# Down product one step later, row addresses read in two parts, one inverse root moved to GpSimd

**Trace summary.** One profiled execution on the slowest core, in us unless ns is written; L12 is line 12 of the kernel. 1 busy time (PEld: TensorE's weight loads), 2 busy tenths in 40 slices (PEclk: granted clock), 3 DMA queues, 4 the chain that ended last, 5 costly groups with the idle time before them and its releaser, 6 DMA issues.

```text
span 227.3 us, 7270 instructions
## 1 busy us (share of the span) xinstructions
PE 169.3 (74%) x2347; PEld 129.8 (57%) x2347; DVE 161.7 (71%) x558; ACT 97.8 (43%) x262; POOL 134.4 (59%) x290
## 2 busy tenths in 40 slices
PE   0426666666666666649999999999999896999980
PEld 0325555555555555547556667667677584666660
DVE  0776666667666667673898999999888675666650
ACT  3660000000000000024989999999975621333330
POOL 7253333333333333368848889999996640678774
PEclk9999999999999999999999999999999999999996
DMA  5792213999930000000000000000000116534333
GB/s 138 217 405 72 36 35 37 156 207 210 209 68 0 0 0 0 0 1 4 1 0 0 3 0 0 3 0 4 1 3 12 47 38 158 122 34 39 35 27 30
DMA packets 19597, 13.39 MB, mean 59 GB/s; under 512 B 1536, under 2 KB 19200, under 8 KB 19328
## 3 DMA queue, kind: packets, MB, share of 16 engines
q1 hardware_dynamic: 16640, 11.44, 22.9%
q0 software_dynamic: 2416, 1.52, 5.5%
q10 hardware_dynamic: 528, 0.26, 0.4%
HBM read 6.45 MB, written 7.75 MB: 62 GB/s over the span
## 4 chain that ended last, share of the span: by engine, by line
PE 39%; issue 27%; POOL 15%; DVE 6%; POOLq 4%; DMA 4%; ACT 1%; SPq 1%; DVEq 0%; ACTq 0%
PE bank L721 12%; PE bank L732 6%; PE bank L961 4%; POOL u_diff L412 3%; POOL u_now L410 3%; POOL u_diff L414 3%; PE bank L936 3%; PE bank L747 3%; DVE hmidT L1258 3%; POOL u_prev L419 3%; DMA slot_rows_dram<-rows,slot 2%; PE bank L697 2%; POOLq L408 2%; PE bank L946 2%; DMA modT_sb<-modT_dram 1%
## 5 line engine op out<-in xcount | busy, mean ns | idle before, releaser
L480 POOL TENSOR_TENSOR probsT<-probsT 128x512 f16<-128x512 f32 x32 | 37.1, 1161 | 6.6 <-ACT probsT L310 6.4
L682 PE MATMUL bank<-inv,kr 128*128 128x1 bf16 (+1 forms) x744 | 24.8, 166 | 21.1 <-DVE inv L1025 17.0
L552 ACT ACTIVATE moved_each<-bank 128x8 f32<-128x8 f32 x31 | 5.5, 177 | 75.1 <-PE bank L691 75.1
L682 PEld LDWEIGHTS bank<-inv,kr 128*128 128x128 bf16 x744 | 22.2, 104 | 23.7 <-DVE inv L1025 19.6
L310 ACT ACTIVATE probsT<-bank 128x512 f16<-128x512 f32 x64 | 34.9, 612 | 0.0
L721 PE MATMUL bank<-kT_head,qT_group 128*128 128x512 f32 x64 | 33.6, 610 | 0.7 <-DVE shifted L1071 0.7
L410 POOL TENSOR_TENSOR u_now<-r_sb,inv 128x8 f32<-128x8 f32 x31 | 7.2, 232 | 44.3 <-DVE inv L1025 39.7
L522 POOL DMA_INDIRECT out_dram<-block_out,block_rows x15 | 23.3, 1555 | 16.1 <-ACT block_out L659 15.2
L732 PEld LDWEIGHTS bank<-ident,probs 128*128 128x128 f32 x128 | 15.8, 141 | 16.5 <-issue 10.7
L1028 DVE TENSOR_TENSOR inv<-inv 128x8 f32<-128x8 f32 x124 | 21.4, 172 | 4.3
L1020 DVE TENSOR_TENSOR_SCAN sums<-bank,floor 128x32 f32<-128x32 f32 x62 | 13.8, 223 | 14.7 <-PE bank L682 14.7
(11 more groups left out here) (187 smaller groups left out, 347.9 us busy)
## 6 DMA issues: line engine op xcount, KB each, us to landing
slot_rows_dram<-block_rows SPq DMA_DIRECT2D x8, 520.0 KB, 12.0
gu_sb<-gate_up_dram SPq DMA_DIRECT2D x1, 2304.0 KB, 10.2
down_sb<-down_dram SPq DMA_DIRECT2D x1, 1152.0 KB, 12.4
block_rows<-slot_rows_dram SPq DMA_DIRECT2D x15, 65.0 KB, 2.0
out_dram<-zero_row_dram SPq DMA_DIRECT2D x1, 960.0 KB, 36.5
out_dram<-y_sb SPq DMA_DIRECT2D x2, 256.0 KB, 2.4
slot_rows_dram<-block_rows SPq DMA_DIRECT2D x1, 455.0 KB, 10.2
x_sb<-x_dram SPq DMA_DIRECT2D x1, 256.0 KB, 4.0
```

What stands on the lines that cost most here:

```text
L480: g.tensor_tensor(probsT16[:, t % RING, 1], probsT[:, t % RING], probsT16[:, t % RING, 0], ALU.subtract).then_inc(split_done, 1)
L682: last = mm(out[:, COLS * b:COLS * b + PARTS - k], upper(matrix[:, k, b, :]), upper(inv[:, side, 0:PARTS - k, b:b + 1]).rearrange("p k b - ...
```

**Old kernel.**

| what | before |
|---|---|
| median of 3 runs | 229.22 us (229.16 to 229.51) |
| time of the profiled execution | 229.4 us |
| its span | 227.3 us |
| PE, DVE, POOL, ACT busy | 169.3, 161.7, 134.4, 97.8 us |
| granted TensorE clock, mean | 0.99 |
| L522, 15 scatters of output rows | 23.3 us busy, mean 1555 ns |
| L961, 60 passes of the down product | 10.6 us busy |

**Task.**

```python
x = x + attention(sinkhorn(x, r, c))             # 8 batches, 128 x 128, 16 heads
h = modulate(x, c)                               # x times a weight per batch
normed = (h - mean(h)) / sqrt(var(h) + 1e-5) * ln_w + ln_b
xf = normed.reshape(-1, 128)                     # 1024 rows
logits = xf @ router_w
top_idx = argmax(logits); top_score = sigmoid(max(logits))
for e in range(8):                               # every row has one expert
    w = where(top_idx == e, top_score, 0)[:, None]
    xe = xf * w
    routed += (silu(xe @ gate[e]) * (xe @ up[e])) @ down[e]
shared = silu(xf @ sh_gate) * (xf @ sh_up) @ sh_down
out = x + h + routed + shared
```

**Modification.** On PE the down product now belongs to block s-3, and stands between gate of s-1 and the transposes of s-2; the loop has one step more, and ACT copies the down result of s-2 in place of s-1. SP reads the first four addresses, waits for the rows, issues four loads, reads the other eleven addresses, and goes on with the two stores and eleven loads. The sum of variance and epsilon of batches 4 and 5 moves from DVE to GpSimd, which already made their power of -0.5; the semaphore counts follow.

```diff
@@ -335,14 +335,15 @@
                          block_rows[:, E:BLOCKS, :]).then_inc(slots_filled, 16)
 
             sp.wait_ge(starts_ready, 1)
-            _, start_of = nc.values_load_multi_w_load_instructions(
-                row_start[0:1, :], engines=[mybir.EngineType.SP], min_val=0, max_val=P * (REGIONS - 1),
-                skip_runtime_bounds_check_because="an expert skips at most its region, and the blocks passed are few")
-            sp.wait_ge(slots_filled, 16 * (E + 1))
-            sp.wait_ge(rows_stored, 16 * B)
-
-            def load(j):
-                sp.dma_start(block_rows[:, j, :], slot_rows[bass.ds(start_of[j], P), :]).then_inc(rows_in[j], 16)
+            def starts(j0, j1):
+
+                _, values = nc.values_load_multi_w_load_instructions(
+                    row_start[0:1, j0:j1], engines=[mybir.EngineType.SP], min_val=0, max_val=P * (REGIONS - 1),
+                    skip_runtime_bounds_check_because="an expert skips at most its region, and the blocks passed are few")
+                return values
+
+            def load(j, start):
+                sp.dma_start(block_rows[:, j, :], slot_rows[bass.ds(start, P), :]).then_inc(rows_in[j], 16)
 
             def store(half):
                 bs = slice(HB * half, HB * half + HB)
@@ -350,12 +351,16 @@
                 sp.dma_start(out[P * HB * half:P * HB * (half + 1), :].rearrange("(b p) f -> p b f", p=P),
                              y_sb[:, bs, :]).then_inc(out_filled, 16)
 
+            early = starts(0, 4)
+            sp.wait_ge(slots_filled, 16 * (E + 1))
+            sp.wait_ge(rows_stored, 16 * B)
             for j in range(4):
-                load(j)
+                load(j, early[j])
+            late = starts(4, BLOCKS)
             store(0)
             store(1)
             for j in range(4, BLOCKS):
-                load(j)
+                load(j, late[j - 4])
             sp.wait_ge(out_filled, 16 * 3)
             sp.wait_ge(out_done, 16 * BLOCKS)
 
@@ -505,7 +510,9 @@
                                          in_=rows[:, b, :], in_offset=None).then_inc(rows_stored, 16)
 
             b0, b1 = GROUPS[1]
-            pool.wait_ge(var_ready, 1)
+            pool.wait_ge(moments_done, b1)
+            g.tensor_scalar(var_eps[:, b0:b1], mv[:, b0:b1, 1], LN_EPS, None, ALU.add).then_inc(row_step, 1)
+            pool.wait_ge(row_step, 2 * HB + 1)
             g.tensor_tensor(rstd[:, b0:b1], var_eps[:, b0:b1], minus_half[:].broadcast_to([P, b1 - b0]), ALU.pow
                             ).then_inc(row_step, 1)
             rest(4)
@@ -610,7 +617,7 @@
 
             def root(b):
 
-                act.wait_ge(var_ready, b - 4)
+                act.wait_ge(var_ready, b - 5)
                 nc.scalar.activation(rstd[:, b:b + 1], var_eps[:, b:b + 1], ACT.Sqrt).then_inc(root_done, 1)
 
             for t in range(B * G):
@@ -645,7 +652,7 @@
             for k in range(1, 2 * FC):
                 shared_silu(k)
 
-            for s in range(BLOCKS + 1):
+            for s in range(BLOCKS + 2):
                 j = s
                 if j < BLOCKS:
                     act.wait_ge(gate_mm, j + 1)
@@ -653,7 +660,7 @@
                         act.wait_ge(hmid_ready, j - 1)
                     nc.scalar.activation(silu[:, j % 2], bank[2 + j % 2][:, 0:FF], ACT.Silu,
                                          scale=block_rows[:, j, P:P + 1]).then_inc(silu_done, 1)
-                j = s - 1
+                j = s - 2
                 if j >= 0:
                     act.wait_ge(down_mm, j + 1)
                     nc.scalar.copy(block_out[:, j, :], bank[7][:, 0:P]).then_inc(block_out_ready, 1)
@@ -919,7 +926,7 @@
                 expert_index[0:1, :], engines=[mybir.EngineType.PE], min_val=0, max_val=E - 1,
                 skip_runtime_bounds_check_because="the kernel takes the minimum with E - 1 of a count")
 
-            for s in range(BLOCKS + 2):
+            for s in range(BLOCKS + 3):
                 j = s
                 if j < BLOCKS:
                     pe.wait_ge(rows_in[j], 16)
@@ -935,8 +942,17 @@
                         pe.wait_ge(sh_silu_done, 2 * FC)
                     mm(bank[2 + j % 2][:, 0:FF], rowsT[:, j % 2], gu_sb[:, bass.ds(expert_of[j], 1), 0:FF],
                        start=True, stop=True).then_inc(gate_mm, 1)
+                j = s - 3
+                if j >= 0:
+                    pe.wait_ge(hmidT_ready, j + 1)
+                    if j >= 1:
+                        pe.wait_ge(block_out_ready, j)
+                    for ch in range(FC):
+                        last = mm(bank[7][:, 0:P], hmidT[:, j % 2, P * ch:P * ch + P],
+                                  down_sb[:, bass.ds(expert_of[j], 1), ch, :], start=(ch == 0), stop=(ch == FC - 1))
+                    last.then_inc(down_mm, 1)
                 j = s - 2
-                if j >= 0:
+                if 0 <= j < BLOCKS:
                     pe.wait_ge(hmid_ready, j + 1)
                     if j == 0:
                         pe.wait_ge(base_ready, 2)
@@ -952,15 +968,6 @@
                         pe.wait_ge(hmid_ready, j - 1)
                     mm(bank[4 + j % 2][:, 0:FF], rowsT[:, j % 2], gu_sb[:, bass.ds(expert_of[j], 1), FF:2 * FF],
                        start=True, stop=True).then_inc(up_mm, 1)
-                j = s - 2
-                if j >= 0:
-                    pe.wait_ge(hmidT_ready, j + 1)
-                    if j >= 1:
-                        pe.wait_ge(block_out_ready, j)
-                    for ch in range(FC):
-                        last = mm(bank[7][:, 0:P], hmidT[:, j % 2, P * ch:P * ch + P],
-                                  down_sb[:, bass.ds(expert_of[j], 1), ch, :], start=(ch == 0), stop=(ch == FC - 1))
-                    last.then_inc(down_mm, 1)
 
         @block.vector
         def _(dve):
@@ -1189,7 +1196,6 @@
             divide(6)
             features(0, bank[0])
             moments(5)
-            variances(4, 6)
             top(0)
             residual(6)
             choice(0)
@@ -1198,7 +1204,7 @@
             slots(0)
             denominators(7)
             divide(7)
-            dve.wait_ge(row_step, 2 * HB + 1)
+            dve.wait_ge(row_step, 2 * HB + 2)
             for b in range(4, 6):
                 normalize(1, b)
             moments(6)
```

**Estimate beforehand.** The prediction took PE's order to bound the block loop, and GpSimd's scatters after the change. Pitches, first-scatter delays and the sum gave 229.22 - 2.25 + 0.2 - 0.4 = 226.8 us, range 226.0 to 227.8 us.

**Effect.** The edit saved 1.2% of the run time.

| what | before | after |
|---|---|---|
| median | 229.37 us of 4 runs (229.16 to 229.61) | 226.69 us of 4 runs (226.45 to 226.76) |
| ratio, 95% interval | | 0.9877 (0.9846 to 0.9908) |
| time of the profiled execution | 229.4 us | 226.67 us |
| its span | 227.3 us | 224.5 us |
| output scatters of GpSimd, busy | 23.3 us, mean 1555 ns | 23.3 us, mean 1556 ns |

A forecast was written before the change was run, and what follows sets the result against it.

The forecast's parts named there:

- PE's order bounds the block loop: Block loop: PE takes 2.07 us a block, 0.56 us of it waiting weight loads; without the wait about 1.51 us.
- GpSimd then sets the pace: Block loop: output scatters at a floor of 1.85 us; 14 pitches fall from 28.16 to 25.9 us, saving about 2.25 us.
- The first output scatter comes 0.1 us later: Start of block loop: 0.1 us allowed for transpose and gate ahead of the first down, 0.1 us more for later stores.
- Reading fewer addresses first gains nothing: SP ahead of the block loads: the 1.60 us address reading ended before the last rows landed, so a shorter first read gains nothing.
- The sum of variance and epsilon is worth 0.4 us: Line to router choice and row scatters: the sum took 0.89 us on DVE, partly hidden behind the logits; 0.4 us gained.
- The strongest way to a slower kernel: Block loop: scatters stretch to about 1.8 us, first one 1 us late; pitch 2.10 us, time about 230.2 us.

**Why the prediction was right, and which of its terms were off.**

The main cause of the measured 2.7 us is the new place of the down product on PE: it took 2.11 us out of the block loop. The rest came from the sum of variance and epsilon, which left DVE. The forecast was 226.8 us (226.0 to 227.8), measured were 226.69 us. Going by its steps:

- *PE's order bounds the block loop, because the down product waits for a copy on DVE that is started just ahead of it.* Right. With the down product of the block before in that place PE's step fell from 2.07 to 1.63 us; the forecast said 1.51 us. It took the 0.56 us in which the weight loads stood still for PE's idle time, while the up product's passes were still running in most of it; PE's own row had it idle for 0.17 us. What went is 0.44 us: from the up product's start to what follows it 0.43 us in place of 0.77 us, and for the down product 0.44 us in place of 0.54 us. This cost the forecast nothing, as PE is not what sets the pace now.
- *GpSimd then sets the pace at 1.55 + 0.30 = 1.85 us a block, which saves 2.25 us.* Right, the mechanism and nearly the size: the 14 pitches (start to start) from first to last output scatter went from 28.16 to 26.05 us, 2.11 us less; the first two pitches are 1.94 and 1.87 us, and hold most of the rest. GpSimd had not idled 0.52 us "in each step", but 0.52 to 0.54 us ahead of nine of the fourteen scatters and 0.30 to 0.41 us ahead of the others; the forecast used the 28.16 us of all pitches, so this did no harm. With the down product moved alone they took 26.05 us too, and the kernel 228.03 us against 229.58 us. With 0.11 us more PE work in each block the changed kernel's pitches stayed at 26.06 us and its time at 226.88 us. A scatter holds GpSimd for 1.55 us and nothing on PE changes that, while the issue of a plain 65 KB load on SP takes 0.33 us. The Trainium skill says in "DMA: Bandwidth & Descriptors", section "SWDGE vs HWDGE vs iDMA", that transfers issued from GpSimd, indirect and accumulating ones among them, get their descriptors from software that runs on that engine. The two durations fit this; no run here shows what GpSimd does in the 1.55 us.
- *The first output scatter comes 0.1 us later for the longer way to it, and 0.1 us for the late stores.* 0.15 us were measured in all from the first load on (7.41 to 7.56 us). With the down product alone moved it was 0.10 us. With the addresses alone read in two parts it was 0.01 us, and the time 229.61 us against 229.58 us: the stores did come 1.2 us later, but their part is nil.
- *Reading fewer addresses first gains nothing.* Right: the read of 15 had ended 1.4 us ahead of the last rows' landing. In the changed kernel PE's weight loads waited 0.49 us for the rows of the fifth block, which load behind the second read, and not with the down product alone moved; GpSimd's pace hides that.
- *The sum of variance and epsilon is worth 0.4 us.* This is the term that was mis-sized: the first row scatter came 0.79 us sooner and the last, for which the block loads wait, 0.66 us; with this part alone it was 0.78 and 0.67 us, and the kernel took 228.77 us against 229.58 us. (What moved is this sum; the inverse root behind it had been on GpSimd before.) The forecast counted only the instruction itself. That part is even a little smaller, 0.30 us: DVE's argmax of the router starts 0.51 us sooner, but the residual addition behind it then waits for its product, and 0.30 us are left by the choice of the expert. The other 0.49 us come from a collision that the earlier start avoids. In the kernel before, the choice of the expert and the scaling of the scores took 0.40 and 0.47 us beside GpSimd's two additions; ahead of them they take 0.19 and 0.16 us. With those additions alone put behind the row scatters, and the slow sum left on DVE, the two took 0.19 and 0.16 us as well, and the first row scatter came 0.49 us sooner.
- *The strongest way to a slower kernel: denser work on DVE stretches each scatter to 1.8 us, and late stores hold the first back by 1 us, 230.2 us in all.* Neither came: a scatter took 1556 ns on average against 1555 ns, and the first came 0.15 us later. The price was also worked out too low: 14 pitches of 2.10 us are 1.24 us over the 28.16 us of before, which with 1 us more, and the 0.4 us for the sum taken off, makes 231.1 us.

The terms that were off cancel in part: 0.14 us too much for the pitches, 0.05 us too much for the first scatter, 0.26 us too little for the sum on DVE. That would make the time 226.6 us; the last instruction also came 0.15 us later behind the last scatter. Stretches that no edit touches vary by more than this between executions, so that the forecast came within 0.1 us is partly luck.

The slow sum itself was most likely the same collision, though no run parted it from GpSimd's work: it took 0.89 us for two elements a lane, and ended at 170.05 us, with GpSimd's subtractions at 170.03 us. In all four traces that have it on DVE it took 0.88 to 0.90 us and ended 0.02 to 0.04 us behind these. The same operation on one element with GpSimd writing no tile took 0.15 us. The Trainium skill has the rule in "Advanced Engine Details and Errata", section "GPSIMD Details": GpSimd shares a read and a write interface with DVE, and conflicts with DVE instructions that have two inputs in SBUF or run in a two-port mode. The trace agrees for the choice, which has two inputs in SBUF; the sum and the scaling have one each, and whether they ran in a two-port mode no run here shows. It does not agree for every pair: in the kernel before the product of hits and order, with both inputs in SBUF, took 0.18 us at 170.49 us beside GpSimd's power (170.14 to 170.86 us), and in the changed kernel the choice took 0.19 us beside that power (170.07 to 170.80 us). So it matters which GpSimd instruction runs, and why the power leaves DVE alone stays open.

Not settled: why the end of the attention comes between 167.52 and 168.07 us in the seven traces. It is 0.24 us sooner in the changed kernel than in the one before, and 0.31 us later in the kernel with only the down product moved, though no changed instruction lies ahead of it.

**What to carry to other kernels.**

Where an engine waits for an evacuation that was started by its own last instruction, give it the work of the item before; then look which engine's busy time plus its fixed gap is the next longest, since the gain ends there. Here it was GpSimd at 1.85 us and not PE at 1.63 us, and that pitch could be read in the old trace from the few scatters that had no wait. To save more work on PE in this loop brings nothing: the next step is fewer or shorter scatters, and that in turn is worth at most 1.85 - 1.63 = 0.22 us a block, by estimate from these two paces, until PE is the limit again. And when a small instruction leaves DVE, look at what runs on GpSimd beside those that follow it: the few tenths of a microsecond by which they moved apart here gained more (0.49 us) than the instruction itself did (0.30 us).

**What the runs showed of the hardware that was not expected.**

- DVE instructions on 4 to 32 elements a lane took 0.40 and 0.47 us beside GpSimd's additions, and 0.19 and 0.16 us apart from them, in two kernels that part them in different ways. Beside GpSimd's power of two elements a lane they were not slowed.
- SP reads 15 addresses in 1.60 us; in two parts they take 0.51 us and 1.18 us, 1.69 us together, so the reading goes by the number of addresses: (1.18 - 0.51) / 7 makes near 0.1 us each, and leaves about 0.1 us of fixed cost, an estimate from these reads.
